# A decoder layer with a mixture of experts: start-up work, late stores and the routers' small steps put at other places and on other engines

### What is the reference?

```python
x = layernorm(x + attn(x, x, x, sa_..., causal=True), ln1_g, ln1_b)
x = layernorm(x + attn(x, encoder_output, encoder_output, ca_..., causal=False), ln2_g, ln2_b)
x = layernorm(x + moe(x, router_w, router_b, e_w1, e_b1, e_w2, e_b2), ln3_g, ln3_b)

def moe(x, rw, rb, w1, b1, w2, b2):
    router_weights = softmax(xf @ rw + rb)
    topw, topi = top_k(router_weights, 2)
    topw = softmax(topw)
    combine = zeros((T, E)).at[arange(T)[:, None], topi].add(topw)
    h = gelu(einsum('td,edf->etf', xf, w1) + b1[:, None, :], approximate=False)
    eo = einsum('etf,efd->etd', h, w2) + b2[:, None, :]
    return einsum('etd,te->td', eo, combine)
```

### What does the change do?

- Start: of the weight loads that stood ahead of the first key stores most move to slots 0 to 4, and x group 2 and context group 0 are loaded by the same rule as later groups. The ones of k_pack are written by GpSimd, whole tiles, not by VectorE; GpSimd fills v_ext in slots -4 and -3. ScalarE does one exponential of one column before it waits for anything but ident. TensorE does 14 matmuls of 512 columns, whose results nobody reads, before the first scores.
- End of the attention: the second router's 8 tile stores move from slots 60 to 63 to SECOND_STORES; its places are split in two parts; the scaling and shift after the last but one norm goes to VectorE (last_gain).
- Second block: pads are filled by VectorE after block 2, not first; both routers' exponentials of logits stand ahead of the first gelu; their exponentials of gaps become powers of e on GpSimd (power_gap); the third router's places and weights stand ahead of block 0, the fourth's after blocks 0 and 1.

```diff
+    def power_gap(self, e):
+        pool = self.nc.gpsimd
+        self.await_(pool, "gap_done", 1)
+        pool.tensor_tensor(self.w1["egap"][:], e, self.w1["gap"][:], ALU.pow).then_inc(self.sems["gap_exped"], 1)
...
-    def places(self, counts):
+    def tile_starts(self, counts):
...
-        link(v.tensor_tensor(w8["pos"][:], w8["within"][:], ahead[now][:], ALU.add))
+        self.starts = ahead[now]
+    def places(self):
+        v, w8, link = self.nc.vector, self.w8, self.link
+        link(v.tensor_tensor(w8["pos"][:], w8["within"][:], self.starts[:], ALU.add))
...
+    LAST_SCORED = UNITS - LEAD - 4
+    SECOND_STORES = ((60, 3), (61, 1), (61, 3), (63, 1), (63, 3), (64, 1), (64, 3), (65, 1))
...
-            into.append((tile[k][:], t[f"L0_xattn_{p}_{w}"]))
+            (rest_loads if (k, w) == (CROSS, "wv") else into).append((tile[k][:], t[f"L0_xattn_{p}_{w}"]))
         into.append((bv[k][:], column(f"L0_xattn_{p}_bv")))
         into.append((bo_rows[k][:], t[f"L0_xattn_{p}_bo"].partition_broadcast(128)))
-        late_loads.append((ln_g_rows[k][:], t[f"L0_xattn_ln{k + 1}_g"].partition_broadcast(128)))
-        late_loads.append((ln_b_rows[k][:], t[f"L0_xattn_ln{k + 1}_b"].partition_broadcast(128)))
+        rest_loads.append((ln_g_rows[k][:], t[f"L0_xattn_ln{k + 1}_g"].partition_broadcast(128)))
+        (late_loads if k == SELF else rest_loads).append((ln_b_rows[k][:], t[f"L0_xattn_ln{k + 1}_b"].partition_broadcast(128)))
     for w, tile in (("wk", wk), ("wq", wq)):
-        late_loads.append((tile[CROSS][:], t[f"L0_xattn_ca_{w}"]))
+        rest_loads.append((tile[CROSS][:], t[f"L0_xattn_ca_{w}"]))
     for w, tile in (("bq", bq), ("bk", bk)):
-        late_loads.append((tile[CROSS][:], column(f"L0_xattn_ca_{w}")))
-    late_loads.append((tables["rw"][:], t["L0_xattn_router_w"]))
-    late_loads.append((tables["rb_rows"][:], t["L0_xattn_router_b"].partition_broadcast(128)))
-    late_loads.append((ln_g_col[:], column("L0_xattn_ln1_g")))
-    late_loads.append((ln_b_col[:], column("L0_xattn_ln1_b")))
-    FIRST_LOADS, EARLY_LOADS, LATE_LOADS = (16 * len(x) for x in (first_loads, early_loads, late_loads))
+        rest_loads.append((tile[CROSS][:], column(f"L0_xattn_ca_{w}")))
+    rest_loads.append((tables["rw"][:], t["L0_xattn_router_w"]))
+    rest_loads.append((tables["rb_rows"][:], t["L0_xattn_router_b"].partition_broadcast(128)))
+    rest_loads.append((ln_g_col[:], column("L0_xattn_ln1_g")))
+    rest_loads.append((ln_b_col[:], column("L0_xattn_ln1_b")))
+    FIRST_LOADS, EARLY_LOADS, REST_LOADS = (16 * len(x) for x in (first_loads, early_loads + late_loads, rest_loads))
+    REST_SLOTS, WARM = 5, 14
...
-                sp.wait_ge(k_ones, 2 * (h + 1))
+                sp.wait_ge(k_ones, h + 1)
...
             if n == FIRST_SLOT:
                 for dst, src in late_loads:
-                    sp.dma_start(dst, src).then_inc(late_in, 16)
-                load_x(2)
-                load_context(0)
+                    sp.dma_start(dst, src).then_inc(early_in, 16)
             for i, kind, g in groups_at(TURN_AT, n + 3):
-                if kind == SELF and g > 2:
+                if kind == SELF and g >= 2:
                     load_x(g)
-                if kind == CROSS and g > 0:
+                if kind == CROSS:
                     load_context(g)
             for h in range(UNITS // 2):
                 if PACK_AT[h] == n:
                     pack(h)
+            if 0 <= n < REST_SLOTS:
+                for dst, src in rest_loads[n::REST_SLOTS]:
+                    sp.dma_start(dst, src).then_inc(rest_in, 16)
...
-                pe.wait_ge(late_in, LATE_LOADS)
                 fold_bias(CROSS)
             if n == -LEAD:
                 pe.wait_ge(consts, CONSTS)
+                for i in range(WARM):
+                    nc.tensor.matmul(n_bank[i % 2][:], ident_b[:], mask[:].rearrange("p h k -> p (h k)"), start=True, stop=True)
...
+        act.wait_ge(ident_done, 1)
+        nc.scalar.activation(exp_seen[:], ident[:, 0:1], ACT.Exp)
         act.wait_ge(first_in, FIRST_LOADS)
         for n in SLOTS_:
-            if n == 0:
-                act.wait_ge(late_in, LATE_LOADS)
+            if n == 7:
+                act.wait_ge(rest_in, REST_LOADS)
...
-        def ones(r):
-            for r0 in (32, 96):
-                v.memset(k_pack[r0:r0 + 32, r].rearrange("p a t -> p (a t)"), 1.0).then_inc(k_ones, 1)
-
...
+        def last_gain(l, g):
+            x = x2_all[:, GB * g:GB * (g + 1), :]
+            over = lambda tile: tile[:].unsqueeze(1).to_broadcast([128, GB, D])
+            dve.wait_ge(z_done, l + 1)
+            v.tensor_tensor(x, x, over(ln_g_rows[CROSS]), ALU.mult).then_inc(gain_done, 1)
+            dve.wait_ge(gain_done, l + 1)
+            v.tensor_tensor(x, x, over(ln_b_rows[CROSS]), ALU.add).then_inc(x2_done, 1)
...
             if (n, u) == (49, 1):
-                r1.places(counts_first)
+                r1.tile_starts(counts_first)
+                r1.places()
...
             if (n, u) == (60, 0):
                 r1.await_(dve, "scattered", 16 * TOPK * FIRST_TILES)
-                r2.places(counts_early)
+                r2.tile_starts(counts_early)
+            if (n, u) == (60, 2):
+                r2.places()
                 r2.weigh()
...
-        for r in range(3):
-            ones(r)
         dve.wait_ge(first_in, FIRST_LOADS)
         for n in SLOTS_:
-            if n == -6:
-                for r in range(3, RING):
-                    ones(r)
             if n == -4:
                 dve.wait_ge(early_in, EARLY_LOADS)
                 spread(SELF)
-                dve.wait_ge(late_in, LATE_LOADS)
                 spread(CROSS)
+            if n == 8:
+                dve.wait_ge(rest_in, REST_LOADS)
             if n == 0:
                 dve.wait_ge(consts, CONSTS)
                 fold(SELF)
@@ -1079,6 +1103,10 @@
                     row_stats(n - 3)
                 if u == 3 and opened(n - 3):
                     row_moments(n - 3)
+                if u == 3:
+                    for l, kind, g in closed_at(n - 5):
+                        if n - 5 >= LAST_SCORED:
+                            last_gain(l, g)
...
-        for kind in (SELF, CROSS):
-            gp.memset(v_ext[kind][:].rearrange("p b h w -> p (b h w)"), 0.0).then_inc(pool_step, 1)
...
+        def values_frame(kind):
+            gp.memset(v_ext[kind][:].rearrange("p b h w -> p (b h w)"), 0.0).then_inc(pool_step, 1)
+            pool.wait_ge(pool_step, 2 + kind)
             gp.memset(v_ext[kind][:].rearrange("p b h w -> p (b h) w")[:, :, 24:25], 1.0).then_inc(v_zeroed, 1)
+        def ones(r):
+            gp.memset(k_pack[:, r].rearrange("p a t -> p (a t)"), 1.0).then_inc(k_ones, 1)
...
-            if 60 <= n < 64 and u in (1, 3):
-                second_router.scatter([2 * (n - 60) + u // 2])
-
+            if (n, u) in SECOND_STORES:
+                second_router.scatter([SECOND_STORES.index((n, u))])
+        ones(0)
+        ones(1)
         for n in SLOTS_:
+            if n == -7:
+                for r in range(2, RING):
+                    ones(r)
+            if n in (-4, -3):
+                values_frame(n + 4)
             if n == 0:
                 pool.wait_ge(consts, CONSTS)
-                pool.wait_ge(late_in, LATE_LOADS)
+                pool.wait_ge(early_in, EARLY_LOADS)
+            if n == 8:
+                pool.wait_ge(rest_in, REST_LOADS)
             if 0 <= (h := n // 2 + 1) < UNITS // 2 and n % 2 == 0:
                 split_shift(h)
             for l, kind, g in closed_at(n - 4):
@@ -1200,7 +1241,8 @@
                     select(n, u)
                 if u == 1:
                     for l, kind, g in closed_at(n - 5):
-                        gain(l, kind, g)
+                        if n - 5 < LAST_SCORED:
+                            gain(l, kind, g)
...
-        pool.wait_ge(self.step, 3)
+        gp.memset(self.euler[:], EULER).then_inc(self.step, 1)
+        pool.wait_ge(self.step, 4)
...
-                    if is_block(n, r, 1):
-                        third.counts()
-                    if is_block(n, r, 3):
-                        wait(pe, plain_done, 2)
-                        fourth.counts()
                     up(*follower(n, r))
                 if is_block(n, r, 0):
-                    fourth.logits(0)
+                    third.counts()
                     fourth.await_(pe, "shift_done", 1)
                 if is_block(n, r, 1):
                     third.await_(pe, "counts_read", 1)
+                if is_block(n, r, 2):
+                    wait(pe, plain_done, 2)
+                    fourth.counts()
...
-            up(0, 0)
             pe.wait_ge(closing.done, 1)
             fourth.turn(0)
+            up(0, 0)
+            third.await_(pe, "shift_done", 1)
+            fourth.logits(0)
...
-                    third.exp_gap()
                     fourth.copy_rows(0, 0)
                     fourth.copy_rows(0, 1)
```

(52 more changed lines are left out.)

### What does the profiler show before the change?

The page is one execution under the profiler, slowest core; times in us unless marked ns, Lnnn a source line. Parts: engine busy times, 40 slices in busy tenths (PEclk is TensorE's granted clock), DMA queues, the critical chain, the costliest instruction groups (busy, mean ns, idle before and its releaser), DMA issues. The chain is left out here.

```text
span 675.0 us, 17748 instructions
## 1 busy us (share of the span) xinstructions
PE 550.7 (82%) x6028; PEld 401.5 (59%) x6067; DVE 377.1 (56%) x1106; ACT 369.2 (55%) x823; POOL 373.4 (55%) x521
## 2 busy tenths in 40 slices
PE   3698998788888987888888778747888999999490
PEld 1245554555655555556565456536788999999230
DVE  7745666566766675765775547525552434343182
ACT  2216676676776686676666557424844444444052
POOL 4206766765448356464338752663377377755274
PEclk9557999899998998999667876767889999999795
DMA  4964564766777688758544420106445555553542
GB/s 124 268 151 107 160 140 120 162 162 156 137 183 169 124 183 233 150 124 165 94 117 122 134 72 3 38 29 163 106 131 163 140 162 155 158 149 102 177 143 73
DMA packets 128165, 91.95 MB, mean 136 GB/s; under 512 B 26360, under 2 KB 117752, under 8 KB 128088
## 3 DMA queue, kind: packets, MB, share of 16 engines
q1 hardware_dynamic: 123544, 81.56, 50.7%
q0 software_dynamic: 4544, 9.38, 4.1%
HBM read 52.14 MB, written 38.24 MB: 134 GB/s over the span
## 5 line engine op out<-in xcount | busy, mean ns | idle before, releaser
L947 DVE TENSOR_REDUCE row_max<-bank 128x4 f32<-128x512 f32 (+1 forms) x256 | 166.8, 669 | 137.5 <-PE bank L658 132.1
L832 ACT ACTIVATE probs<-bank 128x512 f32<-128x512 f32 (+1 forms) x256 | 148.8, 594 | 64.4 <-PE bank L665 60.2
L658 PE MATMUL bank<-k_pack,q_pack 48*128 48x128 bf16 (+1 forms) x1024 | 107.2, 234 | 25.8 <-issue 8.1
L1125 POOL TENSOR_SCALAR_AFFINE_SELECT probs<-probs 128x512 f32<-128x512 f32 x128 | 80.3, 635 | 71.1 <-ACT probs L832 70.6
L658 PEld LDWEIGHTS bank<-k_pack,q_pack 48*128 48x128 bf16 x1024 | 63.8, 101 | 87.0 <-issue 72.5
L665 PE MATMUL bank<-q_pack,k_pack 50*128 50x128 bf16 (+1 forms) x1024 | 107.8, 237 | 0.4 <-ACT probs L832 0.4
L1522 ACT ACTIVATE hidden<-bank,b_all 128x256 f32<-128x256 f32 x156 | 64.8, 472 | 64.0 <-PE bank L1453 63.1
L1463 PE MATMUL bank<-w_all,hidden 128*128 x624 | 79.0, 282 | 7.9 <-ACT hidden L1522 7.1
L1463 PEld LDWEIGHTS bank<-w_all,hidden 128*128 128x128 f32 x624 | 78.1, 198 | 10.6 <-issue 8.8
L1453 PE MATMUL bank<-x_t,w 128*128 128x256 f32 x312 | 75.9, 387 | 0.0
L1698 POOL DMA_INDIRECT result_dram<-result,where x54 | 51.7, 958 | 35.1 <-DVE result L1598 23.8
(11 more groups left out here) (333 smaller groups left out, 991.0 us busy)
## 6 DMA issues: line engine op xcount, KB each, us to landing
q_pack<-q_dram SPq DMA_DIRECT2D x64, 192.0 KB, 4.8
w<-in_L_xattn_e_w SPq DMA_DIRECT2D x39, 256.0 KB
q_dram<-q_parts SPq DMA_DIRECT2D x16, 384.0 KB, 3.2
k_pack<-k_dram SPq DMA_DIRECT2D x32, 192.0 KB, 4.2
k_pack<-k_dram SPq DMA_DIRECT2D x32, 180.0 KB, 3.9
q_dram<-q_parts SPq DMA_DIRECT2D x16, 256.0 KB, 3.7
f_y<-result_dram SPq DMA_DIRECT2D x16, 256.0 KB, 6.1
x_rows<-rows_dram SPq DMA_DIRECT2D x27, 130.0 KB
```

The source lines that it names most:

```text
L658: mm = nc.tensor.matmul(bank[:, i * keys_n:(i + 1) * keys_n], q_pack[r0:r0 + ROWS, r_n, a, j_n * SQ:(j_n + 1) * SQ], k_pack[r0:r0 + ROWS, ...
L832: nc.scalar.activation(probs[0:keys, n % 2, 4 * u:4 * u + 4].rearrange("p h q -> p (h q)"), t_bank[u % 2][0:keys, :], ACT.Exp, scale=SCORE ...
L947: v.tensor_reduce(row_max[:, h % 2, j, NAT_SIDE[u], 4 * (u // 2):4 * (u // 2) + 4], n_bank[u % 2][:, 0:4 * keys].rearrange("p (h k) -> p h ...
L1125: gp.affine_select(out=p, in_=p, compare_op=ALU.is_ge, fill=0.0, base=0, pattern=[[0, 4], [1, SQ]], channel_multiplier=-1).then_inc(select ...
```

### How long did it take before?

| | |
|---|---|
| time, median of 3 runs | 672.49 us (670.11 to 678.3) |
| profiled execution, its time / its span | 676.79 us / 675.0 us |
| PE, DVE, ACT, POOL busy | 82%, 56%, 55%, 55% |
| mean granted TensorE clock | 0.872 |

### What happened to the run time?

The edit cost 1.8% of the run time.

| | before | after |
|---|---|---|
| time, median of 4 runs | 671.68 us | 684.77 us (684.22 to 685.81) |
| span of the profiled execution | 675.0 us | 684.0 us |
| mean granted TensorE clock | 0.872 | 0.87 |

The changed kernel is slower: ratio 1.0178, 95% interval 1.0108 to 1.0247. I had forecast 659. The interval holds 2%, so it stays open whether the loss is more than that. Ratios and their intervals are formed from undisturbed runs only, medians from all runs, so that the two can differ.

A forecast was written before the change was run, and what follows sets the result against it. The prediction took TensorE as the most loaded engine, held up or slow in two stretches, the start and the transition. From 672.5 us it took 9.5 for the start and 4 for the transition: 659 us, range 650 to 667.

The forecast's parts named there:

- The step that the memset of pads goes from the path: Transition to the expert blocks: the memset of pads leaves the path, within 1 us for first gelu and 3 us for the rest.
- The freed chain to the first scores, 4 to 5 us, and about 1 us more from an early table load: Start: key split and key stores no longer wait behind VectorE's k_pack memsets and SyncE's queued loads; 4 to 5 us, plus 1.
- The dummy matmuls ahead of the first scores, counted with 4 us over the next four slots: Start: 14 dummy matmuls raise TensorE's clock, shortening four slots before the first exponential by up to 8 us, half counted.
- The whole start: Start of the kernel, up to the first exponential: freed chain, early table load and higher clock together give 9 to 10 us.
- The step that the start's gain reaches the end whole: Steady attention and expert blocks: no difference expected there, so the sum subtracts the start's 9.5 us in full.
- The first gelu 1 us sooner: Transition: with memset of pads, exponentials of gaps and their tables off the path, the first gelu (471.90) gains 1 us.
- the prediction's other side: GpSimd's larger memsets and late stores delay splits and block's end, deferred loads hit first packs: 675 us; no separate chance.
- Fewer table loads and waits, 3 us over the next blocks: Expert blocks after the first gelu: table loads after blocks 1 and 3, waits and lower clock improve, 3 us in all.
- The sum: Whole kernel: 672.5 less 9.5 at the start and 4 at the transition gives 659 us.

### Why the prediction of a faster kernel was wrong

**The cause of the loss.** The kernel went from 671.68 to 684.77 us because the filling of the pads was moved on VectorE from the front of the second program block to behind block 2's result, while SyncE, which issues its DMAs in program order, waits for the filled pads (rows without a token, stored to DRAM) ahead of the loads of block 5. SyncE stood for 24.3 us, and TensorE, which had run out of rows, waited 17.8 us for block 5. The kernel before with this one move alone took 684.7 us, 13.0 us more than without it. The changed kernel with only SyncE's wait and store put four blocks later took 667.6 us, and with only the memset put back at the front 661.0 to 671.4 us (median 667.65). In the traces, from unit 60's first exponential to the end it took 255.3 us before, 269.6 with this one move and 269.8 with the whole change; 254.1 with the wait and store later and 253.0 with the memset back.

**The step that the memset of pads goes from the path.** This is the step that failed: the prediction put its new place down as a pure gain and had no term for a wait on it. I followed the consumers on VectorE's side (the routers' choices, which do come sooner: the fourth router's last one 61.5 us behind unit 60's first exponential, in place of 67.2) and not the consumer of the memset on another engine, a store in SyncE's queue, nor what stands behind that store: seven blocks' loads that have nothing to do with the pads. The diff did not touch SyncE's code there, and the lines of the kernel showed both the wait and the order. Worked out from the trace before: block 2's result is done at 489.2 us, the memset of 3.3 us would end at 492.5, and with 6 to 9 us until a load is issued and has landed (the trace after has a median landing of 6.0) block 5's rows come at 498.5 to 501.5 us, against a need at 486.4, where the transposes of block 5 began: a loss of 12 to 15 us. Measured: 15.4 us more than before between the results of blocks 2 and 3.

**The freed chain to the first scores, 4 to 5 us, and about 1 us more from an early table load.** Right: the first scores moved from 26.8 to 21.1 us, by 5.7. Of this 1.3 us stood already at ScalarE's first copy (5.1 in place of 6.4 us), ahead of which the table load of 1.28 us no longer comes; the other 4.4 us are the chain. (VectorE did six memsets in a row ahead of the key split, not five as the prediction counts; nothing hangs on it.)

**The dummy matmuls ahead of the first scores, counted with 4 us over the next four slots.** This term was sized wrong: from the first scores to the first exponential it took 25.1 us without the dummies and 23.9 to 24.6 in three kernels with them, so they gave 0.5 to 1.2 us. They brought the granted clock to 1.00 between 16 and 18 us, but between 23 and 25 us it fell to 0.50, the level of 1.2 GHz: TensorE had waited 1.4 to 2.0 us for the packed queries, and it waited again, 0.54 us for VectorE's row maxima, in or just ahead of the fall. In the changed kernel it then stayed at 0.50 to 40 us, although TensorE was busy for 14.5 of the last 15 us; from 30 to 40 us it had been as busy in the kernel before (9.5 of 10 us), at the same clock. The whole start gave 5.6 to 7.3 us at the first exponential (51.7 and 52.0 us in two kernels of the old start, 44.7 to 46.1 in four of the new), where 9 to 10 were forecast. The Trainium skill, TensorE: Matmul & The Clock Gate, Part 1, says that the gate sets the clock by how busy the array has lately been. The rise to 1.00 under the dummies and the fall at the waits agree with it; the 15 us at 0.50 that follow, in which the profile has TensorE busy for 14.5 us, do not.

**The step that the start's gain reaches the end whole.** The sum of the prediction took it so; the traces don't show it. The attention is 64 units in a row. With the old start unit 28 began at 211.6 us in the kernel before with only the memset moved, and at 215.6 in the profile that I predicted from; the four kernels with the new start began it at 209.6 to 210.3, so that 1.3 to 6.0 us are left there of the lead. Against the former the lead shrinks from unit 4 to 8 and from 12 to 16. The second of these stretches takes 24.4 to 24.9 us at a granted clock of 0.87 to 0.89 with the new start, and 21.9 us at 1.00 in the kernel before with only the memset moved; why the clock is lower there was not isolated. By unit 60 no gain of the start can be told any more: the marks lie at 410.4 and 419.8 us with the old start and at 406.8, 410.3, 414.3 and 416.4 with the new, with clocks that differ from execution to execution.

**The first gelu 1 us sooner.** It was not, counted from unit 60's first exponential, near the end of the attention: 52.1 us to the first gelu became 52.0. Within the second program block the way to the gelu did shorten, from 16.5 to 15.0 us; with the memset back at the front it took 16.2, so most of that belongs to the memset. But the block begins 37.0 us after that mark and not 35.6. The prediction had the second router's stores end as late as before; against the mark they ended 2.5 us later (31.8 in place of 29.3 us), as GpSimd's last work of the attention, and the block began 5.1 us behind them, where it had begun 3.7 us behind GpSimd's addition for the norm. This is the part of the prediction's other side (late stores that hold up the block's end) that came true, at 1.4 us. That the stores cause it is read from this order and was not tested alone.

**Fewer table loads and waits, 3 us over the next blocks.** It fits where the stall doesn't hide it. With the memset at the front, results of blocks 0 and 9 are 34.8 us apart, in the kernel before 40.0, where four table loads of 1.28 us stand between them that the change does without. Behind block 12 the kernels run alike, 3.7 us a block.

**The sum.** Forecast: 9.5 + 4 = 13.5 us gained. Measured: without the stall the change gains 0.5% (0.1% to 0.9%) with the store put later and 1.5% (1.0% to 1.9%, from two runs) with the memset put back, 3 to 10 us; the stall of about 15 us turns that into a loss of 13. Even without the stall, both stay short of the forecast: the dummies gave about 1 us of 4, and from unit 60 to the end, where 4 us were forecast, the two traces gain 1.2 and 2.3 us.

### What carries over to other kernels?

When work moves to a later place on one engine, list every wait on its semaphore on all engines, and for each one what stands behind it in that engine's queue: work that never needed the result is held up with it. Here it was a DMA queue that runs far ahead: in the old profile it did not wait for the pads at all, so the profile gave no warning, and only the order in the kernel's lines did. If the filling must be late, the wait and the store have to go behind the last load that the next blocks need.

### What did the runs show of the hardware that I had not expected?

14 back-to-back matmuls of 512 columns brought the granted clock to 1.00, and it fell 5 us behind their end, after TensorE had waited 1.66 us for queries and 0.54 us for row maxima. From 25 to 40 us it then stayed at 0.50, although the profile shows TensorE busy for 14.5 of these 15 us. A load of 130 KB, issued right behind a store of 910 KB, took 9.1 us until its rows were used, and 7.0 and 7.2 us to landing in two other kernels; five such loads ahead of the store landed in 2.3 to 2.8 us. The store's own landing took 9.9 us.
